# Routed experts: gated rows stored to DRAM and gathered for each token, with two reorderings

## The chip, the cores and the metric

The kernel runs on one core of a Trainium2 chip. The metric is the time of one execution on the device in microseconds (us), and the median of several runs counts. A core has TensorE (PE, with its weight loads PEld), VectorE (DVE), ScalarE (ACT), GpSimd (POOL) and SyncE (SP), which here only issues transfers. Each engine runs its own list of instructions in order and waits on semaphores; 16 DMA engines move the data.

## The reference

Two layers of a small model work on x, 4 batches of 128 tokens with 512 features, and on a context of 4 x 2048 rows. What the change touches is the cross-attention at the beginning (16 heads over the 2048 context rows) and the expert layer at the end:

```python
weights = softmax(x @ gW + gb)                       # 15 routed experts
topv, topi = top_k(weights, 3)
gated = (one_hot(topi, 15) * topv[..., None]).sum(-2)
h = gelu(einsum('btd,edf->ebtf', x, rW1) + rb1)      # 512 -> 1024
router_out = einsum('ebtf,efd->ebtd', h, rW2) + rb2  # 1024 -> 512
return shared_enc + einsum('ebtd,bte->btd', router_out, gated) + x
```

Each of the 512 tokens goes to three of fifteen experts, weighted by its gates. A shared expert of 2048 hidden features sees every token.

## The kernel before

Everything stays float32. Where a product must be exact to float32, each operand is split into a leading part and a residue (`_hi`, `_lo`), and three matmuls (hi x hi, hi x lo, lo x hi) make up the product. ScalarE writes the leading part, VectorE or GpSimd the residue.

**Attention** (`batch` on each engine, a loop over three batches and a fourth behind it). A batch has two halves of eight heads, each with a loop over eight blocks of 256 context rows. `context` on ScalarE casts a block to c_hi (L695), GpSimd computes c_lo (L513), and TensorE's `keys_lead` (L1517, needs only c_hi) and `keys_rest` (L1526, needs c_lo) project the keys, `values` the values. `scores` follow in four chunks for each of the two groups of four heads; VectorE masks them and keeps the row maximum (`masked_max`, L1064), ScalarE exponentiates a head's row (`exp_row`, L712), TensorE transposes it (`turn`, L1591), ScalarE and VectorE copy the transposes to SBUF (L719, L1048), and `weigh` (L1575) multiplies them with the values. The first two blocks of the next half are prepared at the end of the half: `keys_lead` stands between the last `turn` and the last `weigh`.

**Expert layer.** The shared expert runs in 16 pieces (`up_shared`, `down_shared`). Beside it VectorE ranks the tokens: the pairs of token and expert are laid out expert after expert in units of 128 slots, at most 30. `plan` holds the expert of each unit and, in its last entry, how many passes the routed loop makes. `entry` (token number and gate) goes by twelve indirect DMAs from GpSimd into `slot_rows` in DRAM (L642), which is read back as `tab`; the normalised tokens are stored in `xn_rows`.

The routed loop takes two units in a pass (s = 0 and 1). For a unit GpSimd gathers its 128 token rows with an indirect DMA (`gather_rows`, L616 and L619), TensorE turns them (`turn_rows`, L1866), ScalarE copies them to xg (L871), TensorE's `up` makes the hidden values in 64 matmuls (L1473), ScalarE applies the gelu and casts (L914, L918), and VectorE takes the residue hU_lo (L1448). The down weights are cast on ScalarE (dU_hi, L925), with their residue from VectorE (dU_lo, L1442), and `down` (L1501) takes 24 matmuls. ScalarE writes the gated result as y_hi (L932), VectorE y_lo (L1434), and `scatter` (L1893) adds it to the four token tiles in PSUM by eight matmuls with `put`, a one-hot matrix of slots against tokens that VectorE builds (`put_unit`, L1412 and L1413). PSUM banks 4 to 7 hold the sums of shared and routed experts until the end, where bias matmuls (L1937) close them and VectorE adds them to xn (L1467).

SP loads a unit's weights (2 MB of m1 when the up of the unit two before is done, 2 MB of m2 when its down is done); these waits stand in its list in the order of the units.

## Time and profile before

| | us |
|---|---|
| median of three runs | 1537.09 (1534.82 to 1537.99) |
| the profiled execution | 1537.72 |
| its span | 1535.7 |
| TensorE busy | 1397.8 (91%) |
| VectorE, ScalarE, GpSimd busy | 816.4, 654.3, 378.7 |
| `scatter` matmuls, all | 61.2 |

The page is of one execution. Its span is counted from the first to the last instruction; 2.0 us of the execution's time lie around it. The attention takes the first half of the span, the routed loop the stretch from 1236 to 1519. Busy shares say little here, as each stretch has its own limit. What an engine waits for, and which wait ends last, is read from the chain of waits and the timelines.

### The profile page before, as it was taken

Reading aid. Unit: us, or ns where it says so; the run is one execution under the profiler, and the core shown is the slowest. Engines: PE = TensorE matmul, PEld = TensorE weight load, DVE = VectorE, ACT = ScalarE, POOL = GpSimd, SP = SyncE. Lnnn points to the kernel's source line nnn. Section 1 sums busy time; section 2 is a strip of 40 time slices with the busy share of each in tenths; the row PEclk is TensorE's granted clock in tenths of the full one; section 3 lists DMA queues with packets and bytes.
Section 4 is the critical chain, followed back from the end, with each engine's and each line's share of the span. In section 5 each row is a group of like instructions: output and inputs, shape, how many; then the busy total and the mean of one; then the engine's idle time right before and its main releaser. Section 6 shows DMA issues by size and latency. Waiting matters only on the chain.

```text
span 1535.7 us, 27191 instructions
## 1 busy us (share of the span) xinstructions
PE 1397.8 (91%) x10666; PEld 1119.8 (73%) x10666; DVE 816.4 (53%) x1762; ACT 654.3 (43%) x1120; POOL 378.7 (25%) x272
## 2 busy tenths in 40 slices
PE   6989999999999999998886899688799899999998
PEld 4969788797879888796444478433577688888886
DVE  3674666556574676556366555627343254545443
ACT  3363544536363454536035234212144364546453
POOL 3313031221313122140242266300067500000000
PEclk9999999999999999999997899789879999999999
DMA  6211111021202121013211211200403287777771
GB/s 208 79 40 59 56 57 56 30 82 56 71 15 71 42 83 56 29 56 132 96 58 56 110 55 55 110 0 0 111 28 111 77 306 275 287 290 289 284 264 62
DMA packets 28939, 161.30 MB, mean 105 GB/s; under 512 B 8481, under 2 KB 8657, under 8 KB 20514
## 3 DMA queue, kind: packets, MB, share of 16 engines
q1 hardware_dynamic: 26770, 154.53, 28.0%
q0 software_dynamic: 2064, 5.29, 1.0%
q8 instruction: 76, 1.25, 0.3%
q14 instruction: 29, 0.24, 0.0%
HBM read 157.66 MB, written 2.14 MB: 104 GB/s over the span
## 4 chain that ended last, share of the span: by engine, by line
PE 41%; DVE 7%; POOL 2%; ACT 1%; issue 1%; DMA 1%; DVEq 0%; ACTq 0%; POOLq 0%
PE ps L1473 19%; PE ps L1501 16%; PE ps L1893 2%; PE ps L1480 1%; DVE arena L1334 1%; DVE stats L960 1%; PE ps L1866 1%; DMA arena<-xn_rows,arena 1%; DVE amax L1190 0%; DVE hU_lo L1448 0%; DVE arena L1181 0%; POOL slot_rows L642 0%; DVE arena L1202 0%; PE ps L1591 0%; PE ps L1698 0%
## 5 line engine op out<-in xcount | busy, mean ns | idle before, releaser
L513 POOL TENSOR_TENSOR c_lo<-xn,c_hi 128x1024 fp32r<-128x1024 f32 x64 | 156.8, 2452 | 500.1 <-ACT c_hi L695 500.1
L1473 PE MATMUL ps<-arena 128*128 128x128 f32 (+4 forms) x1680 | 218.1, 306 | 8.7 <-DVE arena L1181 4.2
L1473 PEld LDWEIGHTS ps<-arena 128*128 128x128 f32 (+3 forms) x1680 | 177.1, 182 | 44.2 <-issue 25.2
L1501 PE MATMUL ps<-wv_hi,c_hi 128*128 128x256 f32 x512 | 149.9, 293 | 5.0 <-issue 5.0
L1591 PE MATMUL ps<-ident,arena 128*128 128x128 f32 x1024 | 136.6, 280 | 18.6 <-ACT arena L712 12.4
L1501 PE MATMUL ps<-wv_lo,c_hi 128*128 128x256 f32 x512 | 146.6, 286 | 0.0
L1501 PE MATMUL ps<-wv_hi,c_lo 128*128 128x256 f32 x512 | 146.5, 286 | 0.0
L1591 PEld LDWEIGHTS ps<-ident,arena 128*128 128x128 f32 x1024 | 109.5, 141 | 49.1 <-issue 14.7
L712 ACT ACTIVATE arena<-arena,negm 128x2048 f32<-128x2048 f32 x64 | 127.9, 1999 | 34.1 <-DVE negm L1074 34.1
L1064 DVE CUSTOM_DVE_ANT_0 arena<-ps,arena,mx 128x512 f32<-128x512 f32 x192 | 135.4, 747 | 7.0 <-issue 7.0
L1027 DVE SCALAR_TENSOR_TENSOR kt_lo<-ps,b_k,kt_hi 128x256 fp32r<-128x256 f32 x128 | 56.0, 479 | 150.3 <-ACT kt_hi L703 150.3
L1517 PE MATMUL ps<-c_hi,wk_hi 128*128 128x256 f32 x512 | 128.1, 287 | 2.0 <-ACT c_hi L695 2.0
L1517 PE MATMUL ps<-c_hi,wk_lo 128*128 128x256 f32 x512 | 126.7, 285 | 0.0
L695 ACT ACTIVATE c_hi<-xn 128x1024 fp32r<-128x1024 f32 x64 | 67.7, 1059 | 122.3 <-PE ps L1501 122.3
L1048 DVE COPY arena<-ps 128x512 f32<-128x512 f32 x144 | 91.8, 684 | 42.9 <-PE ps L1591 42.9
L1501 PEld LDWEIGHTS ps<-wv_hi,c_hi 128*128 128x128 f32 x512 | 99.9, 195 | 14.2 <-issue 11.2
L703 ACT ACTIVATE kt_hi<-ps,b_k 128x256 fp32r<-128x256 f32 x128 | 53.8, 471 | 119.2 <-PE ps L1526 119.2
L1517 PEld LDWEIGHTS ps<-c_hi,wk_hi 128*128 128x128 f32 x512 | 99.0, 193 | 5.7 <-issue 5.7
L1501 PEld LDWEIGHTS ps<-wv_lo,c_hi 128*128 128x128 f32 x512 | 100.1, 196 | 0.0
L1501 PEld LDWEIGHTS ps<-wv_hi,c_lo 128*128 128x128 f32 x512 | 99.9, 195 | 0.0
L1517 PEld LDWEIGHTS ps<-c_hi,wk_lo 128*128 128x128 f32 x512 | 99.1, 193 | 0.0
L1442 DVE TENSOR_TENSOR dU_lo<-arena,dU_hi 128x1024 fp32r<-128x1024 f32 x76 | 88.0, 1220 | 19.5 <-ACT dU_hi L925 19.5
(283 smaller groups left out, 2697.9 us busy)
## 6 DMA issues: line engine op xcount, KB each, us to landing
arena<-in_m SPq DMA_DIRECT2D x42, 2048.0 KB, 7.9
xn<-in_ctx SPq DMA_DIRECT2D x64, 512.0 KB, 3.5
arena<-in_w SPq DMA_DIRECT2D x8, 1024.0 KB, 6.9
arena<-in_mask SPq DMA_DIRECT2D x4, 1024.0 KB, 4.4
arena<-in_wqkv SPq DMA_DIRECT2D x1, 3072.0 KB, 13.1
arena<-in_wm SPq DMA_DIRECT2D x1, 2048.0 KB, 7.9
x<-in_x SPq DMA_DIRECT2D x4, 256.0 KB, 3.6
arena<-in_wq SPq DMA_DIRECT2D x1, 1024.0 KB, 7.9
```

Source lines behind the costliest of these rows:

```text
L513: nc.gpsimd.tensor_tensor(c_lo[:, n % 2, :, :], cx[n % 2], c_hi[:, n % 2, :, :].bitcast(F32), ALU.subtract)\
L695: nc.scalar.activation(c_hi[:, n % 2, :, :], cx[n % 2], ACT.Copy).then_inc(c_hi_ready, 1)
L703: nc.scalar.activation(kt_hi[:, mm, BLK * blk:BLK * blk + BLK], ps[:, KBANK[blk], BLK * mm:BLK * mm + BLK], ACT.Identity, bias=b_k[:, m:m ...
L712: nc.scalar.activation(sp_[h], sp_[h], ACT.Exp, bias=negm[:, h:h + 1], scale=SCALE, accum_out=rowsum[:, at:at + 1]).then_inc(exp_done, 1)
L1027: nc.vector.scalar_tensor_tensor(out=kt_lo[:, mm, cols], in0=ps[:, KBANK[blk], BLK * mm:BLK * mm + BLK], scalar=b_k[:, m:m + 1], in1=kt_hi ...
L1048: nc.vector.tensor_copy(pT[:, 4 * g:4 * g + 4, :], ps[:, TBANK[4 * h + g], :].rearrange("p (c s) -> p c s", s=S))\
L1064: nc.vector.tensor_tensor_reduce(out=sp_[HPC * group + i][:, c, :], in0=ps[:, i, :], in1=mask[:, QW * c:QW * c + QW], scale=1.0, scalar=-3 ...
L1442: nc.vector.tensor_tensor(dU_lo[:, 2 * q:2 * q + 2, :], m2[s][:, 2 * q:2 * q + 2, :], dU_hi[:, 2 * q:2 * q + 2, :].bitcast(F32), ALU.subtr ...
L1473: return nc.tensor.matmul(out, lhsT, rhs, start=(k == 0), stop=(k == n - 1))
L1501: ins = nc.tensor.matmul(out, x_(k), y_(k), start=start and k == 0 and i == 0, stop=stop and k == chunks - 1 and i == 2)
L1517: nc.tensor.matmul(ps[:, KBANK[blk], BLK * mm_:BLK * mm_ + BLK], w[:, k, c:c + P], c_hi[:, slot, k, :], start=mm_ == 0 and k == 0 and w is ...
L1591: ins = nc.tensor.transpose(ps[:, TBANK[i], P * c:P * c + P], sp_[h][:, g, P * c:P * c + P], ident[:, :])
```

## The change

Three things change.

The routed results of all but the last three units no longer go through `scatter`. ScalarE multiplies a unit's down result by its slots' gates into `y_row` (`unit_rows`), SP stores those 128 rows to `y_rows` in DRAM (`store_rows`), and behind the loop GpSimd fetches, for every token, its three rows with twelve indirect DMAs, which VectorE adds to xn (`add_gathered`). Slots that the loop doesn't fill read zero: SP stores zeros to all of `y_rows` (30 x 128 x 512 values) ahead of its other stores. The last three units are written out behind the loop with `put`, `y_hi`, `y_lo` and `scatter`, so the loop makes fewer passes.

In the attention, ScalarE casts the next half's first block ahead of the first exponential, and TensorE's `keys_lead` for it moves from behind the last `turn` to a place behind the fourth head's `weigh`; `keys_rest` now stands ahead of the last `weigh`.

The first two gathers of token rows stand ahead of the last `rest_down` on GpSimd and wait for `row_of` instead of the first `put`.

```diff
 # SP
             sp.wait_ge(slots_ready, 4)
-            sp.dma_start(xn_rows[T:T + 1, :], zero_row).then_inc(rows_stored, 16)
+            sp.dma_start(y_rows.rearrange("(u p) d -> p u d", p=P), zeros.unsqueeze(1).to_broadcast([P, UNITS, D]))\
+                .then_inc(zeros_and_out_stored, 16)
+            sp.dma_start(xn_rows[T:T + 1, :], zeros[0:1, :]).then_inc(rows_stored, 16)
...
+            def store_rows(i, s):
+                sp.wait_ge(y_read, 2 * i + s + 1)
+                sp.dma_start(y_rows[bass.ds((2 * i + s) * P, P), :], y_row[s]).then_inc(y_stored[s], 16)
+            for s in range(2):
+                load_unit(0, s)
+            sp.wait_ge(zeros_and_out_stored, 16)
+            with sp.Fori(0, last) as i:
                 for s in range(2):
-                    load_unit(i, s)
-            load_unit(pairs, 0)
+                    load_unit(i + 1, s)
+                    store_rows(i, s)
+            load_unit(last + 1, 0)
 # GpSimd
+                if n == PIECES - 2:
+                    pool.wait_ge(entries_ready, 2)
+                    gather_rows(0, 0)
+                    gather_rows(1, 1)
                 if n + 1 < PIECES:
                     rest_down(n + 1)
...
-                if n == PIECES - 2:
-                    pool.wait_ge(put_ready, 1)
-                    gather_rows(0, 0)
-                    gather_rows(1, 1)
...
+            pool.wait_ge(turned, 2 * last + 1)
+            gather_rows(2 * last + 2, 0)
+            pool.wait_ge(sum_added, B)
+            pool.wait_ge(zeros_and_out_stored, 16)
+            for s in range(2):
+                pool.wait_ge(y_stored[s], 16 * last)
+            for c in range(TOP1):
+                for t in range(B):
+                    nc.gpsimd.indirect_dma_start(y_slot(c, t), None, y_rows, ...).then_inc(yr_loaded, 16)
 # ScalarE, attention
+                    if ahead:
+                        act.wait_ge(v_ready, NH * b + n0 + NBLK - 1)
+                        context(b, n0 + NBLK)
                     exp_row(half, 0)
...
-                        if ahead and h in (HPC, HPC + 1):
-                            context(b, n0 + NBLK + h - HPC)
+                        if ahead and h == HPC + 1:
+                            context(b, n0 + NBLK + 1)
 # ScalarE, routed
             def unit_rows(i, s):
-                act.wait_ge(put_ready, 2 * i + s + 1)
+                act.wait_ge(piece_down, FC1 * (SH1 + 2 * i + s + 1))
+                nc.scalar.activation(y_row[s], ps[:, 3, :], ACT.Copy, scale=tab_rows[:, bass.ds(4 * i + 2 * s + 1, 1)])\
+                    .then_inc(y_read, 1)
...
+            with act.Fori(0, last) as i:
                 unit_rows(i, 0)
                 unit_lead(i, 1)
                 unit_gelus(i, 1)
                 gathered_rows(2 * i + 2, 0)
                 unit_rows(i, 1)
+                unit_lead(i + 1, 0)
+                unit_gelus(i + 1, 0)
                 gathered_rows(2 * i + 3, 1)
-                unit_lead(i + 1, 0)
+                for s in range(2):
+                    act.wait_ge(y_stored[s], 16 * i + 16)
 # VectorE
-            link(nc.vector.tensor_scalar(total[:, 0:1], end[:, E1 - 1:E1], -1.0, None, ALU.add))
+            link(nc.vector.tensor_scalar(total[:, 0:1], end[:, E1 - 1:E1], -3.0, None, ALU.add))
...
-            with dve.Fori(0, pairs) as i:
-                hidden_rest(i, 0)
-                unit_rest(i, 0)
+            hidden_rest(0, 0)
+            with dve.Fori(0, last) as i:
                 weights_rest(i, 1)
                 hidden_rest(i, 1)
-                dve.wait_ge(scattered, 2 * i + 1)
-                put_unit(2 * i + 2, 0)
-                unit_rest(i, 1)
                 weights_rest(i + 1, 0)
-                dve.wait_ge(scattered, 2 * i + 2)
-                put_unit(2 * i + 3, 1)
-            hidden_rest(pairs, 0)
-            unit_rest(pairs, 0)
+                hidden_rest(i + 1, 0)
+            unit_rest(0, 0)
+            weights_rest(last, 1)
+            hidden_rest(last, 1)
+            dve.wait_ge(scattered, 1)
+            put_unit(2 * last + 2, 0)
+            add_gathered(0)
+            unit_rest(1, 1)
+            weights_rest(last + 1, 0)
+            hidden_rest(last + 1, 0)
+            add_gathered(1)
+            unit_rest(2, 0)
+            add_gathered(2)
 # TensorE, attention
+                        elif ahead and h + 1 == NQ:
+                            pe.wait_ge(scores_masked, NQ * H * b + NQ * HH * (half + 1) - HPC + 1)
+                            keys_lead(b, n0 + NBLK)
+                    if ahead:
+                        keys_rest(b, n0 + NBLK)
+                    weigh(half, HH - 1)
                     if ahead:
                         pe.wait_ge(scores_masked, NQ * H * b + NQ * HH * (half + 1))
-                        keys_lead(b, n0 + NBLK)
-                    weigh(half, HH - 1)
-                    if ahead:
-                        keys_rest(b, n0 + NBLK)
                         keys(b, n0 + NBLK + 1)
```

On TensorE the end of a pass of the routed loop reads, before (the up projection L1473, the scatter L1893, the loop's branch L1921):

```order
L1501 MATMUL ps<-dU_hi,hU_lo 128x512
L1864 REGISTER_ALU
L1866 MATMUL ps<-ident,arena 128x128 x4
L1870 ISA
L1473 MATMUL ps<-arena 128x128 x32
L1893 MATMUL ps<-y_hi,put 128x512
L1893 MATMUL ps<-y_lo,put 128x512
...
L1921 REGISTER_ALU
L1921 COMPARE_AND_BRANCH
```

and now (lines are those of the new file: L1563 the down, L1535 the up, L1931 the turn of gathered rows):

```order
L1563 MATMUL ps<-dU_hi,hU_lo 128x512
L1993 REGISTER_ALU
L1935 ISA
L1535 MATMUL ps<-arena 128x128 x32
L1931 MATMUL ps<-ident,arena 128x128 x4
L1986 REGISTER_ALU
L1986 COMPARE_AND_BRANCH
```

The scatter is gone, and the turn stands behind the up projection, directly ahead of the branch to the next down.

On VectorE the end of the same pass reads, before:

```order
L1434 SCALAR_TENSOR_TENSOR y_lo<-ps,gslot,y_hi 128x512
L1441 ISA
L1442 TENSOR_TENSOR dU_lo<-arena,dU_hi 128x1024
...
L1412 ISA
L1412 COPY gslot<-arena 128x1
L1413 ISA
L1413 TENSOR_SCALAR put<-arena 128x512
L1452 REGISTER_ALU
L1452 COMPARE_AND_BRANCH
L1447 ISA
L1448 TENSOR_TENSOR hU_lo<-arena,hU_hi 128x512
```

and now:

```order
L1492 TENSOR_TENSOR dU_lo<-arena,dU_hi 128x1024
L1497 ISA
L1498 TENSOR_TENSOR hU_lo<-arena,hU_hi 128x512
L1497 REGISTER_ALU
L1498 TENSOR_TENSOR hU_lo<-arena,hU_hi 128x512
L1509 REGISTER_ALU
L1509 COMPARE_AND_BRANCH
```

hU_lo, which stood behind the branch and behind a put, now follows dU_lo at once, and y_lo and the put have left the loop.

On TensorE in the attention, from the fourth head's `weigh` on, before (L1575 weighs, L1591 turns, L1517 and L1526 are the keys):

```order
L1575 MATMUL ps<-arena 32x128 x4
L1591 MATMUL ps<-ident,arena 128x128 x12
...
L1617 REGISTER_ALU
L1511 REGISTER_ALU
L1517 MATMUL ps<-c_hi,wk_hi 128x256
L1517 MATMUL ps<-c_hi,wk_lo 128x256
...
L1526 MATMUL ps<-c_lo,wk_hi 128x256 x8
```

and now (L1637 weighs, L1653 turns, L1579 are the keys):

```order
L1637 MATMUL ps<-arena 32x128 x4
L1680 REGISTER_ALU
L1573 REGISTER_ALU
L1579 MATMUL ps<-c_hi,wk_hi 128x256
L1579 MATMUL ps<-c_hi,wk_lo 128x256
...
L1653 MATMUL ps<-ident,arena 128x128 x12
```

The sixteen matmuls of `keys_lead` now stand between the fourth head's `weigh` and the fifth head's `turn`.

## Rows read from the trace of the kernel before

**Rows 1.** Chain of waits, one pass of the routed loop (start us, us, what)

```profile
1299.01 5.73 PE ps L1501 x24
1304.74 7.14 PE ps L1473 x64
1311.89 1.83 PE ps L1893 x8
1313.72 0.44 PE ps L1866 x4
1314.15 5.46 PE ps L1501 x24
...
1330.53 5.74 PE ps L1501 x24
```

**Rows 2.** One line's instructions: scatter (ns min/median/max, first and last start)

```profile
L1893 PE MATMUL ps<-y_hi,put x76: 387/397/497, 1248.5 to 1528.5; 128*128 128x512 f32 x76
```

**Rows 3.** Stretches: us, busy by engine, PE clock, DMA share, GB/s

```profile
1299.01:1330.53 31.52, 30.05 (x200) 27.01 (x201) 14.36 (x19) 16.91 (x32) 2.40 (x4) 1.00 0.76 284
1088.00:1092.00 4.00, 1.01 (x5) 1.02 (x6) 2.89 (x5) 0.00 (x0) 0.00 (x0) 0.74 0.99 418
1116.00:1118.00 2.00, 2.00 (x12) 2.00 (x11) 0.47 (x2) 1.20 (x2) 0.00 (x0) 0.50 1.02 380
```

**Rows 4.** TensorE's waits over the span (us in total, times, longest)

```profile
PE ps L1591 <- ACT arena L712: 12.4, 8, 1.6
...
PE ps L1501 <- issue: 5.2, 3, 2.6
```

**Rows 5.** Timeline of TensorE, end of an attention half (start, us, what, wait before)

```profile
455.22 2.10 PE L1591 MATMUL ps<-ident,arena 128*128 128x128 f32 x16 [1.56 <-ACT arena L712]
457.69 1.19 PE L1575 MATMUL ps<-arena 128*32 128x128 f32 x32 [0.37 <-ACT arena L725]
...
465.60 2.10 PE L1591 MATMUL ps<-ident,arena 128*128 128x128 f32 x16
469.54 1.08 PE L1575 MATMUL ps<-arena 128*32 128x128 f32 x32
```

**Rows 6.** Timelines of GpSimd and TensorE ahead of the routed loop

```profile
1208.30 1.30 POOL L606 TENSOR_TENSOR u_lo<-arena,u_hi 128x512 fp32r<-128x512 f32 x1
...
1223.36 1.09 PE L1866 MATMUL ps<-ident,arena 128*128 128x128 f32 x4 [6.21 <-DMA arena<-xn_rows,arena]
```

**Rows 7.** Timeline of VectorE in the pass of rows 1

```profile
1306.45 4.63 DVE L1442 TENSOR_TENSOR dU_lo<-arena,dU_hi 128x1024 fp32r<-128x1024 f32 x4 [0.20 <-ACT dU_hi L925]
1311.00 0.68 DVE L1448 TENSOR_TENSOR hU_lo<-arena,hU_hi 128x512 fp32r<-128x512 f32 x1
1313.86 0.69 DVE L1448 TENSOR_TENSOR hU_lo<-arena,hU_hi 128x512 fp32r<-128x512 f32 x1 [2.18 <-ACT hU_hi L918]
```

**Rows 8.** Timelines of SP and GpSimd: row store issued, second entry scatter

```profile
1083.32 0.45 SPq L442 DMA_DIRECT2D xn_rows<-arena  x1
...
1169.42 0.96 POOL L642 DMA_INDIRECT slot_rows<-arena  x1 [0.30 <-issue]
```

**Rows 9.** One line's instructions: gathers of token rows, with issue to landing

```profile
L619 POOL DMA_INDIRECT arena<-xn_rows,arena x20: 976/979/1226, 1214.8 to 1478.8; - x20
...
DMA to landing us min/median/max: 3.4/6.9/8.5
```

**Rows 10.** Two lines of VectorE: two SBUF inputs, and copy from PSUM

```profile
L1418 DVE TENSOR_TENSOR h_lo<-arena,h_hi x9: 691/1486/2439, 1169.8 to 1215.9; 128x512 fp32r<-128x512 f32 x9
...
L1048 DVE COPY arena<-ps x144: 678/681/692, 85.6 to 722.0; 128x512 f32<-128x512 f32 x144
```

**Rows 11.** Chain of waits ahead of the routed loop

```profile
1214.77 8.45 DMA arena<-xn_rows,arena
...
1224.44 3.76 PE ps L1501 x12
```

**Rows 12.** Timeline of ScalarE in the attention half of rows 5

```profile
433.18 2.01 ACT L712 ACTIVATE arena<-arena,negm 128x2048 f32<-128x2048 f32 x1 [4.09 <-DVE negm L1074]
```

More of the change, by code:

```diff
@@ L250, in build @@
         tab_rows = kb(140, 2 * UNITS)
-        zero_row = kb(148, D)[0:1, :]
+        zeros = kb(148, D)
+        y_row = [kb(144, D), kb(146, D)]
+        yr = [kb(80 + 2 * j, D) for j in range(8)]
         chosen = kb(150, B, E1)
@@ L260, in build, with y_slot @@
         hU = kb(128, FC1, P)
+        def y_slot(c, t):
+            return x[:, t, :] if c == 2 else yr[B * c + t]
         xg = kb(132, KC, 2 * P)
@@ L329, in build @@
         xr_loaded = [sem(f"xr_loaded{s}") for s in range(2)]
+        y_read, yr_loaded = sem("y_read"), sem("yr_loaded")
+        y_stored = [sem(f"y_stored{s}") for s in range(2)]
         turned, put_ready, scattered = sem("turned"), sem("put_ready"), sem("scattered")
@@ L448, in _ @@
             sp.wait_ge(plan_ready, 1)
-            pairs = sp.value_load(plan[0:1, UNITS:UNITS + 1], min_val=1, max_val=PAIRS)
+            last = sp.value_load(plan[0:1, UNITS:UNITS + 1], min_val=1, max_val=PAIRS - 1)
             def load_unit(i, s):
@@ L646, in _ @@
                     nc.gpsimd.dma_start(tab, slot_rows.rearrange("(u p) c -> p u c", p=P)).then_inc(entries_moved, 16)
-                if n == PIECES - 2:
-                    pool.wait_ge(put_ready, 1)
-                    gather_rows(0, 0)
-                    gather_rows(1, 1)
             pool.wait_ge(plan_ready, 1)
-            pairs = pool.value_load(plan[0:1, UNITS:UNITS + 1], min_val=1, max_val=PAIRS)
-            with pool.Fori(0, pairs) as i:
+            last = pool.value_load(plan[0:1, UNITS:UNITS + 1], min_val=1, max_val=PAIRS - 1)
+            with pool.Fori(0, last) as i:
                 for s in range(2):
@@ L906, in _ @@
             act.wait_ge(plan_ready, 1)
-            pairs = act.value_load(plan[0:1, UNITS:UNITS + 1], min_val=1, max_val=PAIRS)
+            last = act.value_load(plan[0:1, UNITS:UNITS + 1], min_val=1, max_val=PAIRS - 1)
             def unit_gelus(i, s):
@@ L934, in _ @@
             unit_lead(0, 0)
-            with act.Fori(0, pairs) as i:
-                unit_gelus(i, 0)
+            unit_gelus(0, 0)
+            act.wait_ge(entries_moved, 16 * TOP1 * B + 16)
+            with act.Fori(0, last) as i:
                 unit_rows(i, 0)
@@ L1421, in _, with unit_rest @@
                     dve.wait_ge(entries_moved, 16 * TOP1 * B + 16)
-                    nc.vector.tensor_copy(row_of, tab[:, :, 0])
-                    put_unit(0, 0)
-                    put_unit(1, 1)
+                    nc.vector.tensor_copy(row_of, tab[:, :, 0]).then_inc(entries_ready, 1)
             dve.wait_ge(rows_stored, 16 * (B + 2))
             for t in range(B):
-                ins = nc.vector.tensor_tensor(xn[:, t, :], xn[:, t, :], x[:, t, :], ALU.add)
-            link(ins)
-            pairs = dve.value_load(plan[0:1, UNITS:UNITS + 1], min_val=1, max_val=PAIRS)
-            def unit_rest(i, s):
-                dve.wait_ge(y_hi_ready, 2 * i + s + 1)
+                nc.vector.tensor_tensor(xn[:, t, :], xn[:, t, :], x[:, t, :], ALU.add).then_inc(sum_added, 1)
+            last = dve.value_load(plan[0:1, UNITS:UNITS + 1], min_val=1, max_val=PAIRS - 1)
+            dve.wait_ge(sum_added, B)
+            put_unit(2 * last, 0)
+            put_unit(2 * last + 1, 1)
+            def unit_rest(n, s):
+                dve.wait_ge(y_hi_ready, n + 1)
                 nc.vector.scalar_tensor_tensor(out=y_lo[:, :], in0=ps[:, 3, :], scalar=gslot[:, s:s + 1],
@@ L1886, in down, with scatter @@
                 ins.then_inc(piece_down, FC1)
[L1888 to L1890 removed]
+            def scatter(s, n):
+                pe.wait_ge(y_ready, n + 1)
                 for t in range(B):
@@ L1917, in _ @@
             pe.wait_ge(plan_ready, 1)
-            pairs = pe.value_load(plan[0:1, UNITS:UNITS + 1], min_val=1, max_val=PAIRS)
+            last = pe.value_load(plan[0:1, UNITS:UNITS + 1], min_val=1, max_val=PAIRS - 1)
             pe.wait_ge(xg_ready, 1)
             up(0, 0)
-            with pe.Fori(0, pairs) as i:
+            with pe.Fori(0, last) as i:
                 down(0, i)
@@ L1924, in _ @@
                 up(1, i)
-                scatter(0, i)
                 turn_rows(2 * i + 2, 0, i + 2)
+                pe.wait_ge(y_read, 2 * i + 1)
                 down(1, i)
-                turn_rows(2 * i + 3, 1, i + 2)
                 pe.wait_ge(xg_ready, 2 * i + 3)
                 up(0, i + 1)
-                scatter(1, i)
-            down(0, pairs)
-            scatter(0, pairs)
+                turn_rows(2 * i + 3, 1, i + 2)
+                pe.wait_ge(y_read, 2 * i + 2)
+            down(0, last)
+            pe.wait_ge(xg_ready, 2 * last + 2)
+            up(1, last)
+            scatter(0, 0)
+            turn_rows(2 * last + 2, 0, last + 2)
+            down(1, last)
+            pe.wait_ge(xg_ready, 2 * last + 3)
+            up(0, last + 1)
+            scatter(1, 1)
+            down(0, last + 1)
+            scatter(0, 2)
             for t in range(B):
```

60 lines of the change are left out of this document (38 added, 22 removed).

## The prediction, made before the changed kernel ran

> **What bounds the kernel now.** I read the chain of waits over the last 380 us first, then TensorE's waits over the whole span, then the timelines where the change cuts in. In the routed stretch the chain is TensorE almost alone. One pass of the loop takes two units and lasts from 1299.01 to 1330.53, 31.52 us [rows 1]: a down projection (5.46 us where it follows without a wait), an up projection (7.14), a scatter (1.83), a turn of gathered rows (0.44), the same again, and at the end some 1.5 us in which TensorE waits for VectorE's hidden residue hU_lo (31.52 less the 30.1 of the pieces). The scatter issued 76 y_hi matmuls, four for a unit, so 19 units run: nine passes and a last unit [rows 2]. The weight loads keep the DMA engines 0.76 busy over that pass, at 284 GB/s [rows 3]; they come close behind TensorE.
>
> In the attention stretch TensorE waits once in each of eight halves for the exponential of the second head group: 12.4 us in all, 1.6 at most [rows 4]. In the half shown it is 1.56 us, and 0.37 us more stand ahead of the next weighing [rows 5]. Ahead of the routed loop TensorE waits 6.21 us for the first gathered rows [rows 6].
>
> **The routed loop.** The plan counter now takes pairs with 2i < U - 3 instead of U - 1. Nine passes before mean that U is 18 or 19, and either gives eight now: units 0 to 15 lose their scatter, 16 to 18 keep it. One pass is then two times 5.46 + 7.14 + 0.44, or 26.1 us, if the operands come in time. From the up projection that starts at 1304.74 [rows 1], dU_lo begins at 1306.45 and takes 4.63, the first half of hU_lo is done at 1311.68 and the second at 1314.55 [rows 7]. The next down would now start at 1311.88 + 0.44 = 1312.32 and want its second half 2.7 us later, at 1315.0. Both are in time, by 0.6 and 0.5 us. The 1.5 us at the pass's end came from VectorE, which waited for the second scatter before it built the next put and did hU_lo behind that; this order is gone.
>
> What appears in its place is TensorE's own backward branch, which lay under that wait. It costs between nothing and all of the 1.5 us, since TensorE was ready by then. The attention loop shows up to 2.6 us of issue time at its branch [rows 4], but the routed loop has about an eighth of its matmuls. I take 0.3, near the lower end, as the 1.5 is already accounted for by VectorE. A pass is 26.4 us, a gain of 5.1, times eight **-41.1 us**.
>
> The row copy on ScalarE stands where the y_hi copy stood and costs nothing new. The y_rows store is queued on SP behind the weight load of the same unit, with the next weight load behind it. Two stores of 256 KB at 380 GB/s (the rate at which xn_rows was stored) add 1.4 us a pass to 0.76 x 31.52 = 24.0: 25.4 of 26.4 [rows 3]. Back to back the loads ran at 418 GB/s, by which the 9.5 MB of a pass need 22.7. So the DMA engines stay under TensorE on both counts, barely on the first. ScalarE waits for both stores at the end of a pass, some 10 us after the last was triggered and 3 us before TensorE has anything for it: nothing, and beyond that cover microsecond for microsecond.
>
> **The tail.** The last pair, units 16 and 17, keeps its scatters, but unit 18's down no longer waits for a put: -1.5. Against that stand twelve gathers of 128 rows. Let X be the end of unit 15's down. The last store lands 6 to 9 us after X, with a load of 2 MB (5.0 us at 418 GB/s) ahead of it. Twelve issues at 0.96 busy and a gap of 0.30 take 15 us [rows 8], and the last lands 3.4 to 8.5 us after its start [rows 9]: X + 24 to X + 32. VectorE stops at its first addition until all have landed, and queued behind it are y_lo of unit 17 and dU_lo and hU_lo of unit 18, for which TensorE waits. From the landing on, four additions (2.8, at the 0.68 of a copy of that shape [rows 10]), y_lo (0.7), dU_lo (4.6) and half of hU_lo (0.7) make 8.8 us, and TensorE wants unit 18's down at X + 36.9 (three ups, two downs, two turns and two scatters after X). So the cost is zero up to X + 28 and 4 us at X + 32. I take 1, as no weight load is left by then and 3.4 is the nearer row. Together **-0.5 us**. The last four additions lie beside the last scatter and the bias matmuls.
>
> On these gathers a rule speaks against the change. The trace shows a VectorE operation with two SBUF inputs going from 0.69 to 1.49 us where GpSimd ran beside it [rows 10], while the 20 gathers of the kernel before took GpSimd 976 to 1226 ns each [rows 9]. The Trainium skill, page "SBUF — State Buffer", section "SBUF: two separate sides", says that a DMA issued from GpSimd cannot write its descriptors while VectorE holds the port pair that the two share. By the gathers' rows the term is 1 us; with the rule it is the 7 of rival three below.
>
> **The gathers ahead of the loop.** They now wait for row_of alone and go out ahead of the last rest_down instead of behind it. GpSimd ends the rest_up before it at 1209.60 [rows 6], so with the row copy the first gather starts at 1210.6 instead of 1214.77, where it took 8.45 us beside a weight load that had just been issued [rows 11]. The new one lands between 1214.0 (after 3.4) and 1219.1 (after 8.5 [rows 9]). TensorE is done at 1223.36 - 6.21 = 1217.15 [rows 6], so its wait of 6.2 becomes 0 to 2. The twelve matmuls behind the wait took 3.76 us [rows 11], where the loop's 24 take 5.46; without the wait they should need 2.7, another 1.1. The rest_down, now 1.4 us later, has 2 us of cover. I take **-7.4 us** (bounds 4.1 and 8).
>
> **Attention.** The key matmuls of the next block (1.9 us, between the last turn and the last weighing [rows 5]) move into the 1.56 us wait. The 0.3 that hangs over is absorbed by the 0.37 wait. In their old place the eight keys_rest matmuls now cover the copies. Seven halves have a next block: 7 x 1.8 = **-12.6 us**. The cast of that block (about 1 us) moves on ScalarE ahead of the first exponential, where ScalarE idles 4.09 us [rows 12]. One thing is unknown: GpSimd's c_lo then runs beside the four masked_max operations ahead of that exponential, which it never did. They read PSUM and SBUF. Copies from PSUM stay at 678 to 692 ns, beside GpSimd or not; the operation with two SBUF inputs is the one that doubled [rows 10]. The bounds are 0 and the 2.4 us of one c_lo in each half; I take 0.
>
> **At nothing.** The zeros, 7.9 MB, go on SP's queue at 1083.3, ahead of the row stores. At 380 GB/s they take 21 us, behind two weight loads, and end near 1115. The scatter of entries, whose second issue starts at 1169.42, is the first to wait for what is queued behind them [rows 8]. The cover is some 50 us; without it the price is up to 21.
>
> **Sum.** 41.1 + 0.5 + 7.4 + 12.6 = 61.6 us. The profiled execution took 1537.72 us (span 1535.7), 0.6 above the median of 1537.09. So 1537.7 - 61.6 - 0.6 = **1475.5 us**, with a span of 1474.
>
> **Rivals.**
> One: something else bounds the loop, the branch or the DMA queue. With all of the 1.5 left a pass takes 27.6 to 27.9 us and the kernel 1487; half of it gives 1481. The 25.4 busy us of the DMA engines against 26.4 speak for it, 418 GB/s against. Chance 0.14.
> Two: attention gives nothing, because c_lo stalls masked_max or the copies lose their cover: 1488. The clear split in rows 10 speaks against. Chance 0.08.
> Three: VectorE's dU_lo and hU_lo of unit 17, 5.9 us within the gathers' stretch, hold GpSimd up. The landing goes to X + 34 and the tail's cost from 1 to 7: 1481. It is the rule above. Chance 0.06.
> Four, slower than before: the twelve gathers run one at a time, each only after the one ahead has landed. At 6.9 us each (the median [rows 9]) they end at X + 92, 63 us late, and the whole gain is gone: 1538. At the maximum of 8.5 it is 1557. It decides from 6.8 us a gather. Against it: the scatters of entries went out 1.3 us apart [rows 8]. Chance 0.03.
> Five: the change does not do what it says; the store's way through SP holds ScalarE up so that a pass stays at 31.5 us. Then 1517. Chance 0.02.
>
> **How the numbers follow.** The forecast has 0.67, with 1468 to 1480: the lower end is no branch cost (2.4), an early gather (0.6), a hidden tail (1) and the whole of the attention waits (3 more). The range 1468 to 1490 takes in rivals one to three and leaves out four and five. A measurement of this kernel can tell about 0.2% (3 us) from no change. Faster 0.95; same 0.02 and slower 0.03 are rival four, split at its price, and mishaps.
>
> **What would show it.** A pass of 26.1 to 26.7 us in the new chain, without a wait for hU_lo; no wait for the exponential ahead of the fifth turn of a half, and masked_max no slower than before; the first turn without a wait, near 1204.5; in the tail one wait of VectorE for the gathers, and hU_lo of unit 18 done before TensorE ends unit 17's scatter. The prediction is wrong if a pass exceeds 27.5 us, if the exponential's wait only moves to another turn, or if the tail's wait pushes unit 18's down by over 5 us.

## The result, and the profile after

The changed kernel takes **1469.70 us** (median of 4, 1468.43 to 1469.95), the kernel before 1535.95 us on the same chip. The ratio is 0.9566 (95% interval 0.9549 to 0.9582), 66 us less. The forecast was 1475.5 us, range 1468 to 1490: on the right side, inside the range, 6 us too little gain. The profiled execution took 1469.95 us with a span of 1468.2, against 1537.72 and 1535.7 before.

The chain of waits, one pass of the routed loop and the start of the next (start us, us, what), which answers to [rows 1]:

```profile
1304.64 5.49 PE ps L1563 x24
1310.13 7.14 PE ps L1535 x64
1317.28 0.44 PE ps L1931 x4
1317.71 5.49 PE ps L1563 x24
1323.20 7.14 PE ps L1535 x64
1330.35 0.44 PE ps L1931 x4
1330.79 5.49 PE ps L1563 x24
```

A pass is now 26.15 us of TensorE and nothing else. Neither a wait for hU_lo nor the loop's own branch shows between 1330.79 and what precedes it. The stretch view of the same pass (us, busy by engine, PE clock, DMA share, GB/s), against [rows 3]:

```profile
1304.64:1330.79 26.15, 26.15 (x185) 24.18 (x185) 11.85 (x12) 16.78 (x34) 2.30 (x4) 1.00 0.94 362
```

The DMA engines are 0.94 busy, 24.6 of 26.15 us. They had 0.76. TensorE's waits over the span (us, times, longest), against [rows 4]:

```profile
PE ps L1563 <- issue: 5.8, 2, 3.3
...
PE ps L1637 <- DVE arena L1098: 2.6, 15, 0.2
...
PE ps L1653 <- ACT arena L743: 1.6, 1, 1.6
...
PE ps L1563 <- DVE hU_lo L1498: 0.5, 1, 0.5
```

Before, hU_lo had this row there:

```profile
PE ps L1501 <- DVE hU_lo L1448: 13.3, 9, 1.5
```

The wait for the exponential is left once of eight times (the last half has no next block), the 13.3 us of hU_lo are 0.5, and the 6.2 us for the first gathered rows are gone. ScalarE's own waits have no row for the landing of the stores. The end of the chain, with the tail's gathers:

```profile
1439.66 4.11 DMA x<-y_rows,arena
1444.42 0.94 DVE xn L1505 x2
...
1451.49 0.61 DVE hU_lo L1498
1452.15 5.75 PE ps L1563 x24
```

The last gather lands at 1443.77. Unit 18's down waits 0.51 us for hU_lo and then takes 5.75 us, where a down that waits for nothing takes 5.49; that is the price that the tail paid.

Three places split the gain between the two profiled executions. The turn behind the attention of the second layer (L1831 before, L1896 now) and the first of unit 0's down matmuls, in one line's instructions (ns min/median/max, first and last start), before:

```profile
L1831 PE MATMUL ps<-ident,arena x16: 421/421/474, 1091.0 to 1094.2; 128*128 128x128 f32 x16
```
```profile
L1501 PE MATMUL ps<-dU_hi,hU_hi x152: 389/389/504, 1235.9 to 1524.6; 128*128 128x512 f32 x152
```

and after:

```profile
L1896 PE MATMUL ps<-ident,arena x16: 421/421/474, 1075.9 to 1079.2; 128*128 128x128 f32 x16
```
```profile
L1563 PE MATMUL ps<-dU_hi,hU_hi x152: 389/389/500, 1212.9 to 1457.0; 128*128 128x512 f32 x152
```

So 15.1 us come from everything up to that turn (14.9 of them are there by the last half of the cross-attention), 23.0 - 15.1 = 7.9 from the way to unit 0's down, and 67.5 - 23.0 = 44.5 from the loop and the tail. Eight passes at 31.53 - 26.15 = 5.38, the means of the eight, are 43.0 of that, which leaves 1.5 to the tail.

The attention's share is less clean than its sum. From the start of the third key block of a half to that of the next, in us, worked out from TensorE's timelines:

```
                      half 1   2      3      4      5      6      7
before                85.42  89.52  85.42  90.98  85.44  85.40  84.54
after                 83.85  88.70  83.85  86.59  83.83  83.84  82.95
```

Five halves gain 1.56 to 1.61 each. Halves 2 and 4 end in TensorE's backward branch; they gain 0.8 and 4.4, and 1.8 us lie ahead of the first half, where the change does nothing.

### The profile page after: what moved, and what is told of

It is laid out like the page before. It is cut to its first block, busy times and chain, and to the rows that moved or that the text cites. A ratio compares the mean times of both kernels' runs of the same rounds, so it can differ in the third digit from the quotient of the medians.

```text
span 1468.2 us, 26959 instructions
## 1 busy us (share of the span) xinstructions
PE 1360.4 (93%) x10534; PEld 1091.1 (74%) x10534; DVE 802.3 (55%) x1724; ACT 652.5 (44%) x1119; POOL 390.9 (27%) x282
## 4 chain that ended last, share of the span: by engine, by line
PE 38%; DVE 8%; POOL 3%; issue 2%; ACT 1%; DMA 0%; POOLq 0%; ACTq 0%; DVEq 0%
PE ps L1535 19%; PE ps L1563 16%; PE ps L1542 1%; DVE arena L1384 1%; DVE stats L1010 1%; POOL arena L687 1%; DVE dU_lo L1492 1%; PE ps L1931 1%; DVE amax L1240 1%; DVE arena L1231 0%; PE ps L1763 0%; POOL slot_rows L664 0%; PE ps L1653 0%; DVE arena L1252 0%; POOL u_lo L624 0%
## 5 line engine op out<-in xcount | busy, mean ns | idle before, releaser
L1535 PE MATMUL ps<-arena 128*128 128x128 f32 (+4 forms) x1680 | 217.9, 306 | 8.7 <-DVE arena L1231 4.1
L1535 PEld LDWEIGHTS ps<-arena 128*128 128x128 f32 (+3 forms) x1680 | 177.7, 182 | 44.9 <-issue 25.2
L1563 PE MATMUL ps<-wv_hi,c_hi 128*128 128x256 f32 x512 | 148.5, 290 | 5.8 <-issue 5.8
L1563 PE MATMUL ps<-wv_lo,c_hi 128*128 128x256 f32 x512 | 145.3, 284 | 0.0
L1563 PE MATMUL ps<-wv_hi,c_lo 128*128 128x256 f32 x512 | 145.1, 283 | 0.0
L1653 PE MATMUL ps<-ident,arena 128*128 128x128 f32 x1024 | 136.2, 279 | 7.8 <-DVE arena L1098 6.1
L1653 PEld LDWEIGHTS ps<-ident,arena 128*128 128x128 f32 x1024 | 109.8, 141 | 36.4 <-DVE arena L1098 13.4
L1579 PE MATMUL ps<-c_hi,wk_hi 128*128 128x256 f32 x512 | 127.8, 287 | 2.0 <-ACT c_hi L726 2.0
L1579 PE MATMUL ps<-c_hi,wk_lo 128*128 128x256 f32 x512 | 125.4, 283 | 0.0
L1563 PEld LDWEIGHTS ps<-wv_hi,c_hi 128*128 128x128 f32 x512 | 98.5, 192 | 14.9 <-issue 12.0
L1579 PEld LDWEIGHTS ps<-c_hi,wk_hi 128*128 128x128 f32 x512 | 98.0, 191 | 8.5 <-issue 8.5
L1563 PEld LDWEIGHTS ps<-wv_lo,c_hi 128*128 128x128 f32 x512 | 98.7, 193 | 0.0
L1563 PEld LDWEIGHTS ps<-wv_hi,c_lo 128*128 128x128 f32 x512 | 98.6, 193 | 0.0
L1579 PEld LDWEIGHTS ps<-c_hi,wk_lo 128*128 128x128 f32 x512 | 98.1, 192 | 0.0
## 6 DMA issues: line engine op xcount, KB each, us to landing
y_rows<-arena SPq DMA_DIRECT2D x1, 7680.0 KB, 34.1
```

The costliest lines, as they stand in the source:

```text
L1535: return nc.tensor.matmul(out, lhsT, rhs, start=(k == 0), stop=(k == n - 1))
L1563: ins = nc.tensor.matmul(out, x_(k), y_(k), start=start and k == 0 and i == 0, stop=stop and k == chunks - 1 and i == 2)
L1579: nc.tensor.matmul(ps[:, KBANK[blk], BLK * mm_:BLK * mm_ + BLK], w[:, k, c:c + P], c_hi[:, slot, k, :], start=mm_ == 0 and k == 0 and w is ...
L1653: ins = nc.tensor.transpose(ps[:, TBANK[i], P * c:P * c + P], sp_[h][:, g, P * c:P * c + P], ident[:, :])
```

## The experiments

**VectorE's order alone.** The kernel before; hidden_rest of the next unit moves ahead of the wait for the second scatter.

```diff
             weights_rest(0, 0)
+            hidden_rest(0, 0)
             with dve.Fori(0, pairs) as i:
-                hidden_rest(i, 0)
...
                 weights_rest(i + 1, 0)
+                hidden_rest(i + 1, 0)
                 dve.wait_ge(scattered, 2 * i + 2)
                 put_unit(2 * i + 3, 1)
-            hidden_rest(pairs, 0)
```

> The kernel before with hU_lo of the next unit moved ahead of the wait for the second scatter on VectorE, the scatters kept. If the 1.47 us at the end of a pass are only VectorE's order, nine passes give 13 us: 1523, a pass of 30.05 us. If the wait comes back elsewhere, because the put that now stands behind hU_lo is late for the y_hi copy or the scatter, it stays at 1536. The first makes 1.5 of the 5.4 us a pass a matter of order alone, and 3.7, two scatters, that of the stored rows.

It took 1520.38 us (1519.95 to 1521.56) against 1535.44, ratio 0.9903 (0.9884 to 0.9923): 15 us. Its chain of waits, from the down that had the wait:

```profile
1295.27 5.44 PE ps L1501 x24
1300.70 7.14 PE ps L1473 x64
1307.85 1.83 PE ps L1893 x8
1309.68 0.44 PE ps L1866 x4
1310.12 5.50 PE ps L1501 x24
...
1325.04 5.44 PE ps L1501 x24
```

A pass is 29.77 us: 1.75 less than before, not 1.47. The down that followed the wait took 5.73 us [rows 1] and takes 5.44 here, so 0.3 us went with the wait. Of the 5.38 us a pass, 1.75 are thus a matter of VectorE's order, which needs no store and no gather; 3.63, two scatters, are what the stored rows buy.

**Attention undone.** The changed kernel with TensorE's and ScalarE's part of the attention as before.

```diff
                         if h + 1 < NQ:
                             scores(half, 1, h + 1)
-                        elif ahead and h + 1 == NQ:
...
-                            keys_lead(b, n0 + NBLK)
                     if ahead:
-                        keys_rest(b, n0 + NBLK)
+                        pe.wait_ge(scores_masked, NQ * H * b + NQ * HH * (half + 1))
+                        keys_lead(b, n0 + NBLK)
                     weigh(half, HH - 1)
...
-                    if ahead:
-                        act.wait_ge(v_ready, NH * b + n0 + NBLK - 1)
-                        context(b, n0 + NBLK)
                     exp_row(half, 0)
...
-                        if ahead and h == HPC + 1:
-                            context(b, n0 + NBLK + 1)
+                        if ahead and h in (HPC, HPC + 1):
+                            context(b, n0 + NBLK + h - HPC)
```

> The changed kernel with the attention part undone on TensorE and on ScalarE. If the gain is the wait for the exponential and nothing else, seven halves give back 1.58 us each (the difference that five of the seven halves show between the two traces): 11.1 us, 1481. The forecast's 1.8 a half gives 12.6, 1482. If the 5.2 us that the two halves with the backward branch gained together also belong to the reorder, it gives back 13.1, 1483 or more; if the branch is chance, the five halves alone move by 1.58 and those two by something else.

1483.29 us (1481.58 to 1484.75), ratio 0.9666 (0.9645 to 0.9687), 13.6 us above the changed kernel. In its trace the five halves without the branch are 85.41 to 85.44 us, as before the change: 1.58 each. The two with the branch took 89.80 and 88.32. So 7 x 1.58 = 11.1 us belong to the reorder. The branch halves move by themselves: in the eleven traces of kernels with that branch they take 2.6 to 6.7 us more than their neighbours. The 2.5 us that 13.6 has over 11.1 is of that size; between the two profiled executions the difference is 11.6.

**Half of the reorder.** The changed kernel with only ScalarE's cast (`context`) back in its old place, the last two pieces of the diff above.

> The changed kernel with only ScalarE's part of the attention reorder undone: the cast of the next block stands behind the first exponentials of the second head group again, while TensorE asks for it ahead of the fifth turn. If the two moves belong together, TensorE waits for the cast, some 5 us a half in place of the 1.56, seven halves: 1500 to 1508, slower than with the whole reorder undone. If the cast's place does not matter, 1470.

1520.73 us (1517.74 to 1521.97), ratio 0.9909: 51 us slower than with both halves of the move, more than the 30 to 38 expected. TensorE's timeline and two stretches (up to the wait's end, and behind it):

```profile
382.66 0.58 PE L1576 MATMUL ps<-c_hi,wk_hi 128*128 128x256 f32 x1 [4.96 <-ACT c_hi L726]
```
```profile
378.10:382.60 4.50, 0.00 (x0) 0.00 (x0) 0.02 (x1) 4.50 (x7) 0.00 (x0) 0.93 0.61 233
382.66:386.20 3.54, 3.54 (x16) 3.54 (x17) 0.00 (x0) 3.54 (x4) 2.97 (x2) 0.50 0.00 0
```

The wait is the 5 us that was forecast. Behind it the granted clock is 0.50, the lower of its two levels (1.2 of 2.4 GHz), for as long as keys_lead runs, which then takes 3.58 us where the changed kernel needs 2.02; the fifth turn takes 3.15 for 2.04. In this half that is 2.7 us that the expectation had not counted. Over the seven halves the waits for the cast add up to 34.8 us, and the halves are 51.5 us longer than in the changed kernel, so some 17 us came behind the waits.

**Front undone.** The changed kernel with the first two gathers behind the last rest_down.

```diff
-                if n == PIECES - 2:
-                    pool.wait_ge(entries_ready, 2)
-                    gather_rows(0, 0)
-                    gather_rows(1, 1)
                 if n + 1 < PIECES:
                     rest_down(n + 1)
+                if n == PIECES - 2:
+                    pool.wait_ge(entries_ready, 2)
...
```

> The changed kernel with the first two gathers of token rows behind the last rest_down again. The forecast's term is 7.4 us, the two traces say 7.9: 1477 to 1478, with a wait of about 6 us ahead of the first turn. If the wait was mostly the slow landing of 8.45 us beside a weight load, which the order on GpSimd does not touch, it gives back the lower bound of 4 us: 1474.

1479.31 us (1478.23 to 1485.93), ratio 0.9649 (0.9619 to 0.9680), 9.6 above, with the profiled execution at 1479.03. Its chain shows the old wait whole:

```profile
1200.68 8.23 DMA arena<-xn_rows,arena
1208.91 0.14 issue
1209.05 1.09 PE ps L1931 x4
1210.14 3.88 PE ps L1563 x12
```

TensorE waits 6.0 us, and the twelve matmuls behind it take 3.88 us where the changed kernel's chain has 2.79. In the changed kernel this gather starts at 1195.37 and TensorE uses its rows at 1201.81 without a wait, so there it landed in 6.4 us or less: the later start and the slower landing, 8.23, each have a part. In this trace 7.8 us more than in the changed kernel lie between the turn behind the second layer's attention and unit 0's down. The bound of 4 us is excluded.

**Both reorders without the stored rows.** The kernel before with the attention part and the front part.

> The kernel before with the two reorderings and nothing of the stored rows. If the parts add, 11 to 13 us from attention and 7 to 8 from the gathers: 1515 to 1518, and the stored rows are then worth the remaining 45 to 48 us. If the attention or the gathers gain only together with the stored rows, it stays above 1525.

1516.82 us (1510.61 to 1518.37), ratio 0.9868 (0.9838 to 0.9897): 18.6 us for the two, 47 left for the loop and the tail. The parts add: 11.1 and 7.9 are 19.0. Of the 47, the order of the run above alone has 15.

**Three stores for one.** The changed kernel with each row block written to three tables.

```diff
-                sp.dma_start(y_rows[bass.ds((2 * i + s) * P, P), :], y_row[s]).then_inc(y_stored[s], 16)
+                for rows in (y_rows, y_rows2, y_rows3):
+                    sp.dma_start(rows[bass.ds((2 * i + s) * P, P), :], y_row[s]).then_inc(y_stored[s], 16)
```

> The changed kernel with each row block stored three times, to three tables, 0.5 MB more for each unit. In the changed kernel the DMA engines are 0.94 busy in a pass, 24.6 of 26.14 us, at 361 GB/s. If that share is what it seems, four more stores a pass at 380 GB/s need 2.8 us: 27.4 us a pass, eight passes 10 us, 1480. If the DMA engines only look full and can do 418 GB/s, the rate back to back, 9.44 and 1.05 MB need 25.1 us: no change, 1470.

The four executions took 1468.54, 1472.86, 1479.41 and 1480.88 us (median 1476.14), ratio 0.9626 (0.9597 to 0.9655). In the one that was profiled, the fastest, one pass took 26.83 us: ScalarE waited for a store's landing, and TensorE then 0.4 us for hU_lo. Ahead of the last down it waited 2.2 us. The other passes took 26.15 to 26.19:

```profile
1304.00:1330.00 26.00, 26.00 (x185) 24.06 (x184) 11.85 (x12) 16.80 (x32) 2.30 (x4) 1.00 1.01 400
```

Neither expectation held as a whole. A share of 1.01 at 400 GB/s still kept TensorE fed in that execution, while others of the same kernel lost 3 to 11 us. What set the longer ones apart was not seen, since they have no trace.

**Five stores.** The same with five tables, to see the limit and what waits at it.

> The changed kernel with each row block stored five times. A pass then moves 9.44 and 2.10 MB. With three stores the DMA engines were 1.01 busy at 396 to 408 GB/s and a pass still took 26.14 us. If 402 GB/s is all they can do, a pass takes 28.7 us, eight passes 20 us: 1490. At 418 GB/s it is 27.6 us, 1482. If ScalarE's wait for the landing of the stores comes first (11.6 us in the one pass of the run with three stores that lost time), it is above 1500.

1489.81 us (1486.68 to 1491.40), ratio 0.9699 (0.9676 to 0.9721): the 1490 of 402 GB/s in size, by another way. A stretch, and the chain in a pass that lost time:

```profile
1300.00:1326.00 26.00, 24.28 (x177) 22.45 (x176) 11.33 (x12) 14.63 (x27) 1.95 (x3) 1.00 1.02 424
```
```profile
1293.24 12.02 DMA y_rows<-arena
1306.39 1.03 ACT dU_hi L960
...
1312.03 0.66 DVE hU_lo L1499
1312.73 5.79 PE ps L1564 x24
```

In stretches of 26 us inside the loop the engines move 393 to 424 GB/s, more than assumed. The time goes where rival five had put it: ScalarE waits at the end of the pass until the stores have landed (12.0 us from issue to landing in this pass; 9.2 in the median of this run, 7.6 in that of the changed kernel), starts the next dU_hi late, and VectorE and TensorE follow. With one store, which lands in 7.2 to 8.5 us, no such wait shows. On the rate, the Trainium skill, page "DMA: Bandwidth & Descriptors", section "Bandwidth", has 425 GB/s for a load of 16 MB by one core alone, and some 358 for each of two that share the memory; the 424 here, of loads and stores together, agrees with the first.

**Gathers held, with the additions in place and behind.** The changed kernel with the twelve gathers held until unit 16's scatter is done; and the same with the additions behind y_lo of unit 18.

```diff
             pool.sem_inc(block_free, 1)
+            pool.wait_ge(scattered, 1)
             for c in range(TOP1):
```
```diff
             put_unit(2 * last + 2, 0)
-            add_gathered(0)
             unit_rest(1, 1)
             weights_rest(last + 1, 0)
             hidden_rest(last + 1, 0)
-            add_gathered(1)
             unit_rest(2, 0)
+            add_gathered(0)
+            add_gathered(1)
             add_gathered(2)
```

> The changed kernel with the twelve gathers held until the first scatter of the tail is done, 12.6 us later (1436.6 in place of 1423.98). By the forecast's tail, zero up to a landing 28 us after X and then microsecond for microsecond, the landing goes from X + 29 to X + 41 or 42 and costs 12 us: 1482. If TensorE has more cover than that, it costs less than 8. VectorE is idle beside most of these gathers: if its work is what made two of them take 1.96 and 1.44 us in place of 0.95, all twelve now take about 0.95.

> As the run with the gathers held, and all twelve additions moved behind y_lo of the last unit on VectorE. If VectorE's order is what makes a late landing dear, TensorE no longer waits; the landing at 1456 comes ahead of y_lo's end at 1459.3, twelve additions of 0.63 us end at 1467, and the last four and the store follow: 4 us above the changed kernel, 1473 to 1474. If the landing itself is on the path, it is 1482 as without the move. dU_lo of the last unit now runs beside the gathers: if VectorE's work slows them, some take 1.4 to 2 us again.

Held: 1482.77 us (1476.04 to 1484.82), ratio 0.9651 (0.9619 to 0.9683), 13 above. TensorE's timeline:

```profile
1458.83 0.80 PE L1959 MATMUL ps<-y_hi,put 128*128 128x512 f32 x1 [7.77 <-DVE y_lo L1485]
...
1463.97 0.49 PE L1564 MATMUL ps<-dU_hi,hU_hi 128*128 128x512 f32 x1 [1.67 <-DVE hU_lo L1499]
```

The landing is at 1455.57, which is X + 39.6 (X, the end of unit 15's down, is 1415.95 here); the last down starts 11.1 us later than X + 36.9. The forecast's formula, zero up to X + 28, gives 11.6: from the landing to the last down it has 8.8 us, and the trace has 8.4. With the additions behind: 1470.46 us (1468.21 to 1473.87), ratio 0.9580, the time of the changed kernel, and no wait for hU_lo. So a late landing is dear only through VectorE's order.

The two also settle rival three. GpSimd's timeline with VectorE idle beside it, one row of twelve that read 0.94 or 0.95:

```profile
1443.28 0.95 POOL L688 DMA_INDIRECT arena<-y_rows,arena  x1 [0.31 <-issue]
```

and in the second run, where dU_lo of the last unit falls among the gathers, GpSimd and VectorE:

```profile
1441.48 0.95 POOL L688 DMA_INDIRECT arena<-y_rows,arena  x1 [0.30 <-issue]
1442.73 1.87 POOL L688 DMA_INDIRECT arena<-y_rows,arena  x1 [0.30 <-issue]
1444.90 1.97 POOL L688 DMA_INDIRECT arena<-y_rows,arena  x1 [0.30 <-issue]
1447.17 1.43 POOL L688 DMA_INDIRECT x<-y_rows,arena  x1 [0.30 <-issue]
1448.91 0.95 POOL L688 DMA_INDIRECT x<-y_rows,arena  x1 [0.31 <-issue]
```
```profile
1442.55 4.63 DVE L1493 TENSOR_TENSOR dU_lo<-arena,dU_hi 128x1024 fp32r<-128x1024 f32 x4 [0.19 <-ACT dU_hi L960]
```

Beside dU_lo a gather's issue takes up to twice its time, but not every gather does. In the changed kernel those at 1429.40 and 1430.65 took 0.95 us beside a dU_lo from 1429.49 to 1434.17, and the next two 1.96 and 1.44. What separates them in these runs is which started first: in the eleven traces with these gathers, 31 issues took 1.04 to 1.98 us, and each began when one of VectorE's operations with two SBUF inputs had been running for 0.06 us or more and had at least 0.2 us left. The 24 others that overlap such an operation began ahead of it, at most 0.04 us into it or in its last 0.13 us, and took 0.94 or 0.95. The rule of the Trainium skill ("SBUF — State Buffer", "SBUF: two separate sides") thus agrees in kind. Its price here is some 2.4 us over a dU_lo of 4.6 us, and 1.5 us in the changed kernel (1.96 and 1.44 for two gathers), not the 6 us of rival three: a gather waits out the one operation that it finds running, and the next one no longer holds it.

**The branch of the attention loop.** The changed kernel with TensorE's loop over the batches written out; then with the first four additions of gathered rows moved behind hU_lo of the last unit too; then with VectorE's and ScalarE's loops written out as well.

```diff
-            with pe.Fori(0, B - 1) as b:
-                batch(b, False)
-            batch(B - 1, True)
+            for b in range(B):
+                batch(b, b == B - 1)
```
```diff
-            add_gathered(0)
             unit_rest(1, 1)
             weights_rest(last + 1, 0)
             hidden_rest(last + 1, 0)
+            add_gathered(0)
             add_gathered(1)
```

> The changed kernel with TensorE's loop over the batches of the attention written out four times, the other engines' loops kept. In the changed kernel the two halves that end in the backward branch took 88.70 and 86.59 us against 83.84 for the others: 4.9 and 2.7 us more. If the branch makes that, both come down to 83.84 and the kernel to 1462; the spread between executions should shrink too. If the instructions must be fetched anyway and TensorE waits for them wherever they come from, the halves stay and it is 1470.

> As the run without the branch, and the first eight additions of gathered rows moved behind hU_lo of the last unit on VectorE. The 0.51 us ahead of the last down are then gone: 0.5 to 0.8 us below the run without the branch, 1461, which two medians can hardly tell apart; the trace should show no wait for hU_lo there. If VectorE is late with y_lo of the last unit instead, the wait ahead of the last scatter grows from 1.56 us and nothing is won.

> As the run without TensorE's branch and with the additions moved, and the batch loops of VectorE and ScalarE written out as well. With TensorE's loop alone written out, the two halves came to 86.36 us in one run and 87.8 in the other instead of 83.84: VectorE's own return, 2.7 us of issue time, was late next and TensorE waited 2.44 us for its copy. If the returns are all there is, both halves come to 83.85: 5 us below the run with the additions and TensorE's loop alone, 1461. If GpSimd's or SP's loop is late after that, or the fetching itself, it stays at 1466.

TensorE's loop alone: 1474.21 us (1469.53 to 1474.99), ratio 0.9591 (0.9568 to 0.9615). No gain: the expected 8 us did not come. Halves 2 and 4 came down to 83.87 and 83.83 us, as expected, but halves 3 and 5 now took 87.84 and 87.81. With the additions moved (the expectation says eight, but four of these stood behind hU_lo already): 1466.10 us (1464.78 to 1469.75), ratio 0.9558 (0.9539 to 0.9577), halves 3 and 5 at 86.35 and 86.36, and no wait ahead of the last down. Of the 10.2 us between these two profiled executions, 4.2 lie behind the start of unit 16's down, 3.0 in the two halves and 2.7 ahead of the first half. The 4.2 are the price of a landing at X + 31.1 in the first run, behind which the last down waited, with a first matmul of 0.80 us and five more of 0.63 for 0.39:

```profile
1455.78 0.80 PE L1563 MATMUL ps<-dU_hi,hU_hi 128*128 128x512 f32 x1 [2.54 <-DVE hU_lo L1498]
```

So the moved additions are worth more than the 0.5 to 0.8 us that was expected of them, when a landing comes late. In the two halves the clock has a part, 0.65 to 0.78 behind the wait in the first trace and 1.00 in the second. In both, VectorE and TensorE read like this (the second run):

```profile
208.39 0.69 DVE L1084 COPY arena<-ps 128x512 f32<-128x512 f32 x1 [2.68 <-issue]
```
```profile
215.30 0.50 PE L1624 MATMUL ps<-kt_hi,q_hi 32*128 32x512 f32 x4 [2.44 <-DVE arena L1084]
```

VectorE's own branch was late next. With all three loops written out: **1455.02 us** (1453.67 to 1455.27, five executions), ratio 0.9470 (0.9457 to 0.9483), 14.7 below the changed kernel, with the moved additions (0.8 us from unit 16's down to the end). All seven halves take 82.93 to 82.99 us, so the two branches are gone. The other halves lost a further 0.9 each, as half 7, which belongs to the batch that was always written out, had in the changed kernel (82.95 for 83.84). With TensorE's loop alone written out they had stayed at 83.83 to 83.87, so the 0.9 came with VectorE's and ScalarE's code: TensorE's waits for VectorE's copies ahead of the turns went from 6.1 to 1.6 us, and those for its row maxima from 5.9 to 4.3. The two branches stand in one row of TensorE's waits, for the 5.8 above:

```profile
PE ps L1561 <- issue: 0.2, 1, 0.2
```

On the cause, the Trainium skill, page "Runtime: NRT & Kernel Launch", section "Instruction fetch mechanics", says that a taken branch to code no longer held on the engine has to fetch it first. The rows agree in that the issue time (5.8 us for TensorE's two returns in the changed kernel, 2.68 for one of VectorE's here) comes at the returns and goes with them; the fetch itself was not measured.

## Why the prediction was right, and where not

**Loop, -41.1; measured -43.0.** The mechanism held: 26.14 us a pass and no wait for hU_lo in it. The step that missed is the 0.3 us for the branch of the routed loop, "between nothing and all of the 1.5": it costs nothing that a row shows. Eight times 0.26 is the 2 us. The run with VectorE's order alone shows in addition that a pass could have been had at 29.77 without any stored row.

**DMA at 25.4 busy us of 26.4.** Measured 24.6 of 26.15, nearer to the cautious of the two rates. Rival one (1481 to 1487) was nearer than its outcome says: at 0.94 nothing was lost; at 1.01 three of four executions lost 3 to 11 us, and with five stores all lost 17 to 22.

**Tail, -0.5; measured -1.5.** X is 1414.7. The last store landed at X + 9.3, just past the 6 to 9, the last gather at X + 29.1 in 24 to 32, and the price was 0.5 for the 1 that was taken. The way from the landing to unit 18's down was put at 8.8 us and is 8.4, with the landing at X + 29.1 here, X + 31.1 with TensorE's loop alone and X + 39.6 with held gathers; a down that doesn't wait comes at X + 36.8. So the cover ends at X + 28.4, and the landing moves by 2 us between executions. Left out of the sum was one turn of 0.44 us, that of rows for a unit 19 which is never computed: L1866 ran 80 matmuls, L1931 runs 76.

**Front, -7.4; measured -7.9.** The first turn starts at 1201.8 without a wait, and the twelve matmuls behind it took 2.79 for the 3.76 [rows 11].

**Attention, -12.6; measured 11.1 from the reorder.** The step that was mis-sized is the 1.8 a half: 1.58. keys_lead took 1.84 us in its old place (from 467.70 to 469.54 [rows 5]), and with the two waits of 1.56 and 0.37 that is 3.77. In its new place it takes 2.02, and the next weighing waits 0.17 for VectorE's copies: 2.19. That c_lo beside masked_max would cost nothing held: the 192 such operations with a running maximum took 743 to 754 ns, and 740 to 753 before. In the half that answers to [rows 5], GpSimd and VectorE:

```profile
422.18 2.41 POOL L531 TENSOR_TENSOR c_lo<-xn,c_hi 128x1024 fp32r<-128x1024 f32 x1 [7.34 <-ACT c_hi L726]
```
```profile
422.04 0.75 DVE L1114 CUSTOM_DVE_ANT_0 arena<-ps,arena,mx 128x512 f32<-128x512 f32 x1
```

That the turn behind the second layer's attention came 15.1 us earlier, more than forecast, is 1.8 us ahead of the first half and 2 us in the two halves with branches. The runs show both to be a matter of the execution and not of the change: the first half's third key block starts between 41.0 and 44.8 us in the fourteen traces, at 44.66 in the run with the attention undone and at 44.82 in one with the reorder.

**At nothing, the zeros.** The cost was nothing, but SP was held in a way that the forecast had not told. SP's timeline:

```profile
1067.65 0.43 SPq L450 DMA_DIRECT2D y_rows<-arena  x1
1068.13 23.17 SPq L452 DMA_DIRECT2D xn_rows<-arena  x1
```

The zeros went out at 1067.65, which is the 1083.3 of [rows 8] less the 15.6 us gained by then, and landed 34.1 us later at 1101.8, where the forecast's 1115 becomes 1099.4. The small store queued behind them held SP for 23.17 us. The cover, some 50 us, took both.

**Rivals.** Two is excluded by the halves, three is real in kind and a quarter of its price, four by the gap of 0.30 us between gathers with their landings overlapped, five by the pass. Together the terms miss by 1.9, 1.0, 0.5 and -1.5 us, 1.9 in sum; the other 4 us of the 67.5 between the two spans are start and branches. By the medians, 66.3, the part of chance is 2.8.

## What to carry to other kernels

Before work is moved off an engine, ask what part of its wait is only an order: here 1.75 of 5.38 us a pass came from a queue on VectorE that could have been changed alone. A DMA share that reads 0.94 may cost nothing and still leave little room: 362 GB/s in a pass became 400 with three stores and up to 424 with five, and what cost time then was the wait for a landing, so a later change there must be priced at that wait too. And when a wait of some microseconds goes or comes, look for slower matmuls behind it.

## What was not expected of the hardware

An idle TensorE can cost more than its idle time: behind a wait of 4.96 us the clock was at 0.50 and the next 2.0 us of matmuls took 3.6; behind 7.77 us in the run with held gathers a scatter's matmul took 0.63 us for 0.39. Behind 2.44 us, in the run with the additions moved and TensorE's loop written out, the clock stayed at 1.00. A return of the attention loop cost 2.5 to 6.7 us over the plain half, on TensorE first and on VectorE when TensorE's was gone. A DMA of 7.9 MB issued on SP in 0.43 us held the next, small one for 23 us.
